# Inner products of slot means and slot weights: split into five single-pass products, with rows laid out 128 and 64

**Profiler page.** How to read it: one execution, slowest core, us unless ns; L and a number is a source line. 1 busy time by engine, 2 the same in 40 slices (tenths; PEclk the granted TensorE clock), 3 DMA queues, 4 the chain that set the end, 5 groups by cost and what they waited for, 6 DMA issues and landing times. The chain is left out here.

```text
span 1564.3 us, 26795 instructions
## 1 busy us (share of the span) xinstructions
PE 1346.8 (86%) x9528; PEld 1079.4 (69%) x9528; DVE 901.4 (58%) x1847; ACT 697.6 (45%) x1480; POOL 424.7 (27%) x343
## 2 busy tenths in 40 slices
PE   4389999999888884689999999999999999999744
PEld 2266666666566662577888878878888788787633
DVE  7637777777765553554754656547546566473234
ACT  5365655556334443254544444545444445353100
POOL 3504433444432221122213232222222322222100
PEclk9999999999999996899999999999999999999977
DMA  2000000000012225033352532522525325236887
GB/s 38 0 1 22 22 22 11 22 22 22 21 71 108 109 109 174 0 84 82 88 156 73 153 98 71 166 80 80 164 73 157 93 67 166 80 89 204 235 270 255
DMA packets 150887, 146.95 MB, mean 94 GB/s; under 512 B 9553, under 2 KB 145842, under 8 KB 150802
## 3 DMA queue, kind: packets, MB, share of 16 engines
q1 hardware_dynamic: 146450, 139.53, 29.9%
q10 hardware_dynamic: 4352, 6.29, 1.1%
HBM read 91.26 MB, written 41.94 MB: 85 GB/s over the span
## 5 line engine op out<-in xcount | busy, mean ns | idle before, releaser
L1807 POOL TENSOR_TENSOR x_w1l<-x_w1r,x_w1h 128x1024 fp32r<-128x1024 f32 x64 | 152.0, 2375 | 388.6 <-ACT x_w1h L1708 388.6
L1768 ACT ACTIVATE x_gl<-pair,x_b1T 128x512 f32<-128x512 f32 x128 | 88.0, 687 | 250.7 <-PE pair L1467 249.6
L1640 DVE SCALAR_TENSOR_TENSOR x_av<-pair,x_b1T,x_gl 128x512 f32<-128x512 f32 x128 | 95.8, 750 | 158.4 <-ACT x_gl L1768 158.4
L1483 PE MATMUL pair<-x_w2r,x_av 128*128 128x192 f32 x1024 | 177.9, 327 | 6.9 <-DVE x_av L1640 6.3
L1483 PEld LDWEIGHTS pair<-x_w2r,x_av 128*128 128x128 f32 x1024 | 167.0, 190 | 15.1 <-DVE x_av L1640 8.0
L1463 PE MATMUL pair<-x_sAh,x_w1h 128*128 128x512 f32 x256 | 113.0, 441 | 9.9 <-POOL x_w1l L1807 7.0
L811 DVE RECIPROCAL a_rden<-a_den 96x512 f32<-96x512 f32 x32 | 107.0, 3343 | 2.7 <-ACT a_den L952 2.7
L1464 PE MATMUL pair<-x_sAl,x_w1h 128*128 128x512 f32 x256 | 100.5, 393 | 0.0
L1466 PE MATMUL pair<-x_sB,x_w1h 128*128 128x512 f32 x256 | 100.3, 392 | 0.0
L1465 PE MATMUL pair<-x_sAh,x_w1l 128*128 128x512 f32 x256 | 100.3, 392 | 0.0
L1467 PE MATMUL pair<-x_sB,x_w1l 128*128 128x512 f32 x256 | 100.2, 391 | 0.0
(11 more groups left out here) (212 smaller groups left out, 2980.8 us busy)
## 6 DMA issues: line engine op xcount, KB each, us to landing
x_w1r<-in_L_ffn_w SPq DMA_DIRECT2D x64, 256.0 KB, 3.2
x_w1r<-in_L_ffn_w SPq DMA_DIRECT2D x128, 128.0 KB, 3.1
yn_d<-a_qp SPq DMA_DIRECT2D x16, 768.0 KB, 3.4
arena<-yn_d SPq DMA_DIRECT2D x16, 768.0 KB, 6.7
x_w2r<-in_L_ffn_w SPq DMA_DIRECT2D x32, 384.0 KB, 3.3
x_oS<-x_os SPq DMA_DIRECT2D x128, 96.0 KB, 2.2
c_o2b<-o_d SPq DMA_DIRECT2D x16, 768.0 KB, 10.2
h_d<-a_h SPq DMA_DIRECT2D x16, 384.0 KB, 2.4
```

Of the source, the lines that this page charges most:

```text
L1483: ins = mm(out, av[:, (NHC * e + h) % (NHC + 2), cols], w2r[e % 2][:, h, :], start=h == 0, stop=h == NHC - 1)
L1640: v.scalar_tensor_tensor(av[:, n % (NHC + 2), :], bank[n % 2][:, :], b1T[:, c:c + 1], gl[n % 2][:, :], ALU.add, ALU.mult).then_inc(u_act, 1)
L1768: f_(gl[n % 2][:, :], bank[2 + n % 2][:, :], ACT.Gelu_apprx_tanh, bias=b1T[:, c:c + 1]).then_inc(u_gl, 1)
L1807: p.tensor_tensor(w1l[j % 2][:, :, :, :].rearrange("p a c n -> p (a c n)"), w1r[j % 2][:, :, :, :].rearrange("p a c n -> p (a c n)"), w1h[ ...
```

**Old kernel.**

| what | value |
|---|---|
| time, median of 3 runs | 1568.01 us (1565.11 to 1571.31) |
| the profiled execution | 1566.15 us, span 1564.3 us |
| mean granted clock of TensorE | 0.967 |
| busy: PE, DVE, ACT, POOL | 86%, 58%, 45%, 27% |
| GpSimd subtraction of 128x1024 (L1807) | 2375 ns, 64 times |
| ScalarE copy of 128x1024 to a high part (L1708) | 1048 ns, 64 times |

**Task.**

```python
ns = S1 // E2
m = S1 // ns                                     # 4 means of 4 slots each
means = yn.reshape(b, G, E1, m, ns, d).mean(axis=4)
se2 = jnp.einsum('bGkmd,kdf->bGkmf', means, w_slot2)      # 512 x 192 by 192 x 768 for each k
se2 = se2.reshape(b, G, E1, m, E2, d).transpose(0, 1, 2, 4, 3, 5)
se2 = _l2norm(se2) * scale
logits2 = jnp.einsum('bGksd,bGkemd->bGksem', yn, se2)
disp2 = jax.nn.softmax(logits2, axis=3)
comb2 = jax.nn.softmax(logits2.reshape(b, G, E1, S1, E2 * m), -1)
slots2 = jnp.einsum('bGksd,bGksem->bGkemd', yn, disp2)
u = jnp.einsum('bGkemd,kedh->bGkemh', slots2, w1) + b1[None, None, :, :, None, :]
```

**Modification.** The width 192 is laid out over partitions as 128 rows and then 64 rows, the last 64 held twice (partitions 0 to 63 and 64 to 127). The means and the slot weights are each split into a high part (ScalarE copies to the single-pass type) and a low part (GpSimd subtracts), and `inner` sums five products for each half of the output columns instead of two fp32 products. The slots and the slot weights are loaded with the doubled rows by further loads, where before a ScalarE copy doubled the columns of the slots. ScalarE makes the high part of means 0 and 1 right after evictions 1 and 3, that of the weights after eviction 1, stacks the low parts of the weights' last 64 rows after eviction 5, and makes the high parts of means 2 and 3 after `inner` 0 and 1. A scratch tile moves into `dm`, and two semaphores of the late loads become one.

```diff
             "p (a b c) -> p a b c", b=dims[-2], c=dims[-1])
 
     yk = front(P, 1, TE, D + DB)[:, 0]
-    ykT = front(F, 1, 2, TE * P)[:, 0]
-    mT = front(F, 1, 2, ROWS)[:, 0]
-    ws = front(F, 1, 2, E2 * D)[:, 0]
-    sqj = sb("sqj2", [P, E2, D])
+    ykT = front(P, 1, 2, TE * P)[:, 0]
+    mT = front(P, 1, 2, ROWS)[:, 0]
+    ws = front(P, 1, 2, E2 * D)[:, 0]
+    wsh, wsl = (sb(n, [P, 2, E2 * D], F32R) for n in ("wsh", "wsl"))
+    mh = [sb(f"mh{i}", [P, 2, P], F32R) for i in two]
+    ml = [sb(f"ml{i}", [P, 2, P], F32R) for i in two]
     s_ss = sb("s_ss", [P, E2])
     s_sv = sb("s_sv", [P, E2])
     s_sr = sb("s_sr", [P, E2])
     se = [front(P, 1, E2, D)[:, 0] for i in two]
-    seT = front(F, 2, TE, P)
+    seT = front(P, 2, TE, P)
     lm = [sb(f"lm{i}", [P, 4, P]) for i in two]
     mc = sb("mc", [P, 4])
...
     rzi = sb("rzi", [P, 4])
     cmT = sb("cmT", [P, TE, P])
     dm = front(P, 1, TE, P)[:, 0]
+    sqj = dm.rearrange("p t n -> p (t n)")[:, TE * P - E2 * D:].rearrange("p (e d) -> p e d", e=E2)
     sAh = sb("sAh", [P, E2, ROWS], F32R)
     sAl = sb("sAl", [P, E2, ROWS], F32R)
...
     s_zero = sem("b1_cleared")
-    yk_dup, s_ws, s_b1, s_b2 = sem("yk_doubled"), sem("ws_loaded"), sem("b1_loaded"), sem("b2_loaded")
+    s_ws, s_b1, s_b2 = sem("ws_loaded"), sem("b1_loaded"), sem("b2_loaded")
     s_yk = [sem(f"yk_loaded{h}") for h in two]
     s_w1 = [sem(f"w1_loaded{i}") for i in two]
     s_w2 = [sem(f"w2_loaded{i}") for i in two]
     w1_hi, w1_lo = sem("w1_hi"), sem("w1_lo")
     b1_mm, b1_ev = sem("b1_mm"), sem("b1_ev")
     yT_mm, yT_ev, mean = sem("yT_mm"), sem("yT_ev"), sem("mean")
+    ws_hi, ws_lo, m_hi, m_lo = sem("ws_hi"), sem("ws_lo"), sem("mean_hi"), sem("mean_lo")
     se_mm, se_sq, se_v, se_r, se_n = (sem(n) for n in ("se_mm", "se_sq", "se_v", "se_r", "se_n"))
     seT_mm, seT_e0, seT_e1 = (sem(n) for n in ("seT_mm", "seT_e0", "seT_e1"))
...
             for h in two:
                 tiles = slice(h * TE // 2, (h + 1) * TE // 2)
                 sp.dma_start(yk[:, tiles, 0:D], src[:, tiles, :]).then_inc(s_yk[h], 16)
-            if exists(NR * (f - 1) + NR - 1):
-                sp.wait_ge(se_mm, 1)
-                sp.wait_ge(se_mm, NR * (f - 1) + NR)
-            sp.dma_start(ws[:, :, :], g["w_slot2"].rearrange("e (c p) n -> e p c n", c=2)[f]).then_inc(s_ws, 16)
+                sp.dma_start(yk[:, tiles, D:D + DB], src[:, tiles, P:D]).then_inc(s_yk[h], 16)
+            if exists(f - 1):
+                sp.wait_ge(ws_lo, 1)
+                sp.wait_ge(ws_lo, f)
+            sp.dma_start(ws[:, 0, :], g["w_slot2"][f, 0:P, :]).then_inc(s_ws, 16)
+            for r in two:
+                sp.dma_start(ws[r * DB:(r + 1) * DB, 1, :], g["w_slot2"][f, P:D, :]).then_inc(s_ws, 16)
             if isinstance(f, int) and f == 0:
                 sp.wait_ge(s_zero, 1)
...
         def turn_slots(f, i):
 
             if i == 0:
-                pe.wait_ge(s_yk[0], 16 * f + 16)
+                pe.wait_ge(s_yk[0], 32 * f + 32)
                 if exists(8 * (f - 2) + 7):
                     pe.wait_ge(x_ev, 8 * (f - 2) + 8)
                 if exists(f - 1):
                     pe.wait_ge(b1_ev, f)
             if i == 4:
-                pe.wait_ge(s_yk[1], 16 * f + 16)
+                pe.wait_ge(s_yk[1], 32 * f + 32)
             if i < 2:
                 if exists(2 * NQ * (f - 1) + 2 * NQ - 1):
                     pe.wait_ge(s2_lo, 2 * NQ * (f - 1) + 2 * NQ)
@@ -1352,21 +1359,24 @@
                 pe.wait_ge(yT_ev, 8 * f + i - 1)
             for c in two:
                 for t in two:
-                    ins = tr(bank[5 + i % 2][0:F, (2 * c + t) * P:(2 * c + t + 1) * P], yk[:, 2 * i + t, c * F:(c + 1) * F], ident)
+                    ins = tr(bank[5 + i % 2][:, (2 * c + t) * P:(2 * c + t + 1) * P], yk[:, 2 * i + t, c * P:(c + 1) * P], ident)
             ins.then_inc(yT_mm, 1)
 
         def inner(f, k, r):
 
             if r == 0:
-                pe.wait_ge(s_ws, 16 * f + 16)
+                pe.wait_ge(ws_hi, 2 * f + 2)
                 pe.wait_ge(yT_ev, 8 * f + 8)
-            pe.wait_ge(mean, NR * f + r + 1)
+            pe.wait_ge(m_lo, NR * f + r + 1)
             if exists(NR * f + r - (2 if k is None else 1)):
                 pe.wait_ge(se_n, NR * f + r - (2 if k is None else 1) + 1)
             for h in two:
-                for c in two:
-                    ins = mm(bank[INNER_BANKS[r % 2 if k is None else 0][h]][:, 0:2 * D], mT[:, c, r * P:(r + 1) * P], ws[:, c, h * 2 * D:(h + 1) * 2 * D],
-                             start=c == 0, stop=c == 1)
+                out, cols = bank[INNER_BANKS[r % 2 if k is None else 0][h]][:, 0:2 * D], slice(h * 2 * D, (h + 1) * 2 * D)
+                mm(out, mh[r % 2][:, 0, :], wsh[:, 0, cols], start=True, stop=False)
+                mm(out, mh[r % 2][:, 0, :], wsl[:, 0, cols], start=False, stop=False)
+                mm(out, ml[r % 2][:, 0, :], wsh[:, 0, cols], start=False, stop=False)
+                mm(out, mh[r % 2][:, 1, :], wsh[:, 1, cols], start=False, stop=False)
+                ins = mm(out, ml[r % 2][:, 1, :], wsh[:, 1, cols], start=False, stop=True)
             ins.then_inc(se_mm, 1)
 
...
             if exists(NR * f + r - (1 - c)):
                 pe.wait_ge(seT_e0 if c else seT_e1, NR * f + r - (1 - c) + 1)
             for e in range(E2):
-                ins = tr(bank[7][0:F, e * P:(e + 1) * P], se[r % 2][:, e, c * F:(c + 1) * F], ident)
+                ins = tr(bank[7][:, e * P:(e + 1) * P], se[r % 2][:, e, c * DB:c * DB + P], ident)
             ins.then_inc(seT_mm, 1)
 
...
             for j in range(4):
                 t = 4 * q + j
                 for c in two:
-                    ins = mm(bank[5][:, j * P:(j + 1) * P], ykT[:, c, t * P:(t + 1) * P], seT[:, c, t, :],
+                    rows = slice(c * DB, P)
+                    ins = mm(bank[5][:, j * P:(j + 1) * P], ykT[rows, c, t * P:(t + 1) * P], seT[rows, c, t, :],
                              start=c == 0, stop=c == 1)
             ins.then_inc(l_mm, 1)
...
         def slots2(f, k, i):
             q, c = i // 2, i % 2
             pe.wait_ge(t_d, NQ * f + q + 1)
-            if i == 0:
-                pe.wait_ge(yk_dup, f + 1)
             if i == 0:
                 if k is not None:
...
         def means(f, r):
 
             dve.wait_ge(yT_ev, 8 * f + 2 * r + 2)
+            if exists(NR * (f - 1) + r):
+                dve.wait_ge(m_lo, NR * (f - 1) + r + 1)
             for c in two:
                 ins = v.reduce_sum(mT[:, c, r * P:(r + 1) * P].rearrange("p (m q) -> p m q", q=2 * GQ),
...
             if i % 2:
                 r = i // 2
                 dve.wait_ge(seT_mm, 2 * (NR * f + r) + 2)
-                v.tensor_copy(seT[:, 1, 4 * r:4 * r + 4, :].rearrange("p t (e n) -> p t e n", e=E2),
-                              bank[7][0:F, :].rearrange("p (e t n) -> p t e n", e=E2, t=4)).then_inc(seT_e1, 1)
+                v.tensor_copy(seT[DB:P, 1, 4 * r:4 * r + 4, :].rearrange("p t (e n) -> p t e n", e=E2),
+                              bank[7][DB:P, :].rearrange("p (e t n) -> p t e n", e=E2, t=4)).then_inc(seT_e1, 1)
 
         def logits(f, q):
...
 
         def turn_slots(f, i):
             act.wait_ge(yT_mm, 8 * f + i + 1)
-            f_(ykT[:, :, 256 * i:256 * (i + 1)], bank[5 + i % 2][0:F, :].rearrange("p (c n) -> p c n", c=2),
+            f_(ykT[:, :, 256 * i:256 * (i + 1)], bank[5 + i % 2].rearrange("p (c n) -> p c n", c=2),
                ACT.Copy).then_inc(yT_ev, 1)
-            if i == 7:
-
-                for h in two:
-                    act.wait_ge(s_yk[h], 16 * f + 16)
-                f_(yk[:, :, D:D + DB], yk[:, :, P:D], ACT.Copy).then_inc(yk_dup, 1)
+
+        def split_ws(f):
+            act.wait_ge(s_ws, 48 * f + 48)
+            if exists(f - 1):
+                act.wait_ge(se_mm, NR * f)
+            f_(wsh[:, :, :], ws[:, :, :], ACT.Copy).then_inc(ws_hi, 1)
+
+        def stack_ws(f):
+            act.wait_ge(ws_lo, f + 1)
+            f_(wsh[DB:P, 1, :], wsl[DB:P, 1, :].bitcast(F32), ACT.Copy).then_inc(ws_hi, 1)
+
+        def mean_hi(f, r):
+            act.wait_ge(mean, NR * f + r + 1)
+            if exists(NR * f + r - 2):
+                act.wait_ge(se_mm, NR * f + r - 1)
+            f_(mh[r % 2][:, :, :], mT[:, :, r * P:(r + 1) * P], ACT.Copy).then_inc(m_hi, 1)
 
         def inner(f, k, r):
...
                 r = i // 2
                 act.wait_ge(seT_mm, 2 * (NR * f + r) + 1)
                 f_(seT[:, 0, 4 * r:4 * r + 4, :].rearrange("p t (e n) -> p t e n", e=E2),
-                   bank[7][0:F, :].rearrange("p (e t n) -> p t e n", e=E2, t=4), ACT.Copy).then_inc(seT_e0, 1)
+                   bank[7][:, :].rearrange("p (e t n) -> p t e n", e=E2, t=4), ACT.Copy).then_inc(seT_e0, 1)
 
         def exp(f, q):
...
             for name, i in order:
                 if name == "turn_slots":
                     turn_slots(f, i)
+                    if i in (1, 3):
```

(36 more changed lines are left out.)

**Predicted.** TensorE, busy 97.8 of 100 us, was taken to bound the kernel while front and back halves run together. `inner` -24, ScalarE's wait +26 and the first front +4 gave +6 us: 1572 us, range 1556 to 1588.

**Effect.** New time over old: 1.0464, so slower.

| | before | after |
|---|---|---|
| time, median | 1567.26 us (1565.11 to 1571.31, 4 runs) | 1640.17 us (1636.67 to 1642.11, 4 runs) |
| ratio to the kernel before | 1 | 1.0464, 95% interval 1.0441 to 1.0487 |
| span of the profiled execution | 1564.3 us | 1637.6 us |
| mean granted clock of TensorE | 0.967 | 0.948 |

The account below looks back on a forecast made before the run.

Parts of the forecast that it names:

- The gain in `inner`: In `inner`, ten single passes replace eight fp32 passes: 0.87 us saved a call, 3.5 per expert, 24 over seven fronts.
- The wait of ScalarE: After eviction 1, ScalarE waits 2.1 us for VectorE's sum, then splits weights, about 1.5 us; with turn 7, 3.7 per expert.
- first term: TensorE's turn 4, waiting for eviction 2, would run near 909.7 instead of about 906.4.
- A further 0.5 us for turn 7: The same wait after eviction 3 delays eviction 5, which turn 7 waits for: some 0.5 us more.
- The term of 3.7 us: Loss per expert from ScalarE's late evictions at the turns: 3.7 us, 26 us over seven, eating the gain.
- The first front: Alone, at clock 0.71: chain about 6 us longer, further loads 2, faster products give back about 4: +4 us.
- The one near 1553 us: Other queued TensorE work makes late evictions cost only 1 us per expert; faster by over 0.5% had chance 0.24.
- The one near 1588 us: Late activations and GpSimd's later subtractions also hold up products with `w1`; slower by over 0.5% had chance 0.36.
- The sum: Whole kernel: -24 + 26 + 4 = +6 us, so about 1572 us, too little to call a change.

**Why the prediction was wrong.**

The forecast was 1572 us, no clear change: faster `inner` products, paid back by a wait of ScalarE. Measured were 1640.17 us against 1567.26, 4.6% slower. The main cause is one that the forecast did not have: the new layout makes the logits products alternate between 128 and 64 rows, and each change of the row count makes TensorE pause. With these products on 128 rows throughout (the added rows cleared once, so the sums stay the same), the changed kernel took 1589.32 us, so this is worth 51 of the 73 us. Put alone into the kernel before, 64 rows in each second product took it from 1565.59 to 1621.37 us (ratio 1.0356), though that kernel does less work: it leaves 32 of the 192 terms out of each logit.

From one expert to the next the kernel took 103.36 us before and 110.96 after, 7.60 more. Point by point:

- **The gain in `inner`**, forecast at 0.87 us a call and 3.5 us per expert, was right: a call fell from 2.58 to 1.76 us, 0.82 us less, 3.3 us per expert. Not forecast was that 0.5 us of it is lost right behind: the transposes that follow `inner` waited for VectorE 1.3 us in all before and 4.9 after, over seven experts.
- **The wait of ScalarE** for the sum of means 0, and the split of the weights behind it, was right in mechanism and in its first term: TensorE was forecast to run its turn 4 of the slots (counted from 0) 3.3 us late and stood still 3.21 us before it. A further 0.5 us for turn 7 was forecast, and TensorE's waits hold only the one per expert (22.4 us in seven, the longest 3.2). What the forecast lacked is that TensorE's clock falls behind a standstill of this length: 0.81 and 0.85 in the two stretches of 5 us that hold one of these standstills and what follows it. With ScalarE's and GpSimd's new work moved two or three turns later, the kernel took 1606.80 us, the wait was gone, the clock read 1.00, and an expert took 4.67 us less; so about 1.5 us of it are left for the clock. The term of 3.7 us should have been 4.7.
- **The first front**, which is the front half of expert 0 and runs alone, was forecast to take 4 us more by later loads and a longer chain. To the first logits it took 4.5 us more (from the issue of the first load, 603.6 to 648.9 us before and 605.2 to 655.0 us after), which is close to the forecast. From there to the transpose of the biases it took 12.8 us more (45.5 us instead of 32.7), which was not forecast; with 128 rows in all logits products it is 32.3 us, so this too is the logits. (The expert stage itself began 1.6 us later; the three make the 18.9 us by which the first transpose of the biases came later.)
- **The rivals** of the forecast did not come true. The one near 1553 us had other work fill the wait for the late evictions; TensorE stood 3.2 us in each of seven experts. The one near 1588 us had GpSimd's subtractions hold up the products with `w1`: over seven experts TensorE waited 1.3 us for them before and not at all after.
- **The sum**, +6 us, was added to the one profiled execution of 1566 us; added to the median of 1568.01 it gives 1574. That is small beside the miss.
- **The step that failed** is one that the forecast left out: it took the sum to be complete with `inner`, ScalarE and the first front, and so put the logits at nothing without a reason, although the diff also changes their operands from 96 + 96 to 128 + 64 rows. The columns are the same, so by columns they cost the same. But a call of logits, eight products, went from 1.71 to 3.24 us, 6.1 us per expert and 43 us over seven. When every second tile's two products change places, so that the number of rows changes 4 times per call and not 8, a call takes 2.48 us: 0.19 us per change of row count in both cases. In the first front the same pauses come with TensorE at half clock: from 660 to 680 us the clock is 0.50 after the change, and with 128 rows throughout it is 1.00 and 0.83. All four calls take 5.70 us there, where with 128 rows throughout three of the four take 1.95.

These two stretches show this (busy time of PE, PEld, DVE, ACT, POOL, then the clock). After the change:

```profile
660.00:670.00 10.00, 8.43 (x28) 6.27 (x28) 5.22 (x8) 1.26 (x2) 0.00 (x0) 0.50 0.00 0
670.00:680.00 10.00, 9.22 (x29) 6.45 (x28) 5.89 (x12) 1.26 (x2) 1.15 (x2) 0.50 0.01 2
```

With 128 rows in all logits products:

```profile
660.00:670.00 10.00, 7.16 (x59) 6.35 (x57) 9.70 (x18) 2.55 (x5) 1.45 (x2) 1.00 0.01 2
670.00:680.00 10.00, 6.39 (x40) 5.73 (x40) 8.35 (x15) 5.74 (x10) 1.41 (x2) 0.83 0.00 0
```

TensorE reads as busier with 28 records in 10 us than with 59: at half clock busy time says little on work done.

The books per expert nearly close: +6.1 for the logits, +4.7 for the standstill and the clock, +0.5 for the wait behind `inner` and -3.3 for `inner` make +8.0, and +7.60 were measured; where the 0.4 between them lie is open. With both losses mended, the logits on 128 rows and ScalarE's work later, the split products show their gain: the kernel took 1552.79 us, 0.9913 of the kernel before (interval 0.9890 to 0.9937).

**What to carry to other kernels.**

When a diff changes how a width is laid over the partitions, price every product that reads the layout, not only the one that the change is about; and where products with different numbers of rows follow each other, pad the short one with zeros to the full rows, or order them so that the number changes seldom. Where TensorE is the bottleneck, a wait put into an in-order engine that also evicts its banks can cost more than its own length, here 3.2 us and then 1.5 us of clock: place such work some steps behind what it waits for (two or three turns were enough here). Two losses that add up can hide a gain, so mend them one by one and together before giving the change up.

**What was not expected of the hardware.**

- A change between products of 64 rows and of 96 or 128 rows costs 0.19 us at full clock: a call of eight products takes 1.71 us with no change, 1.53 us more with 8 and 0.77 us more with 4. At half clock two records and a change take 0.72 us, four and a change 1.15 us (starts of the weight loads), so a change is worth about 0.3 us there, an estimate. Going between 96 and 128 rows, as the kernel before does around its logits, shows no such pause (1.71 us for eight products, the same as with 128 rows throughout).
- TensorE's granted clock fell to its lower level behind a standstill of 3.2 us in six of seven experts: in the one at 940 us it stayed at 1.00. Why some were spared is not settled here.
- While the logits alternated in the first front, TensorE stayed at half clock with a busy share of 84 to 92%. From 660 to 680 us the clock is 0.50 in all four kernels that run with 64-row products among wider ones, and 0.83 to 0.91 in the three that do not, the kernel before among them. Why is not shown here.
